# A one-block vision transformer: output laid out with tokens on partitions, and the order of TensorE's work changed in five places

**Trace summary.** How to read it: one execution, slowest core, us unless ns; L and a number is a source line. 1 busy time by engine, 2 the same in 40 slices (tenths; PEclk the granted TensorE clock), 3 DMA queues, 4 the chain that set the end, 5 groups by cost and what they waited for, 6 DMA issues and landing times. The chain is left out here.

```text
span 71.4 us, 2149 instructions
## 1 busy us (share of the span) xinstructions
PE 62.4 (87%) x890; PEld 56.0 (78%) x890; DVE 44.5 (62%) x94; ACT 38.3 (54%) x76; POOL 31.9 (45%) x44
## 2 busy tenths in 40 slices
PE   4999999999899999992969959999965899999840
PEld 3678788889799999991948839979855689999730
DVE  1000059288979849977989964368994216589970
ACT  5200005703859759673499895836660593897000
POOL 7400425898567279997994000000089089100000
PEclk9999999999999999999999999999999999999998
DMA  0999999999400000000000000000000000000044
GB/s 5 274 292 328 375 392 412 409 339 405 173 14 0 9 0 0 0 9 0 9 0 0 14 5 0 0 9 0 0 0 0 0 0 0 0 0 0 9 146 148
DMA packets 3497, 6.74 MB, mean 94 GB/s; under 512 B 400, under 2 KB 1312, under 8 KB 3488
## 3 DMA queue, kind: packets, MB, share of 16 engines
q1 hardware_dynamic: 3488, 6.60, 25.9%
HBM read 6.08 MB, written 0.52 MB: 93 GB/s over the span
## 5 line engine op out<-in xcount | busy, mean ns | idle before, releaser
L486 PE MATMUL psum<-sq_hi,mlp_t 128*128 128x256 f32 x32 | 8.1, 289 | 1.6 <-POOL sq_lo L1015 1.2
L594 ACT ACTIVATE std<-mv,eps_sb 128x1 f32<-128x1 f32 x8 | 2.2, 292 | 13.5 <-DVE mv L774 13.5
L1009 POOL TENSOR_TENSOR kqv_sb<-head_sb 128x512 f32<-128x512 f32 x3 | 3.2, 1062 | 13.5 <-ACT head_sb L720 13.5
L720 ACT ACTIVATE head_sb<-psum,fc_scale 128x256 f32<-128x256 f32 x16 | 6.5, 473 | 2.6 <-PE psum L465 2.6
L486 PE MATMUL psum<-sq_lo,mlp_t 128*128 128x256 f32 x32 | 7.8, 280 | 0.0
L486 PEld LDWEIGHTS psum<-sq_hi,mlp_t 128*128 128x128 f32 x32 | 6.0, 188 | 2.2 <-issue 2.2
L456 PE MATMUL psum<-zt_hi,fc_t 128*128 128x256 f32 x32 | 6.8, 285 | 0.3 <-ACT zt_hi L603 0.3
L770 DVE TENSOR_TENSOR h<-psum,pos_sb 128x256 f32<-128x256 f32 x4 | 1.6, 412 | 8.7 <-PE psum L305 8.7
L456 PE MATMUL psum<-zt_lo,fc_t 128*128 128x256 f32 x32 | 6.6, 279 | 0.0
L305 PE MATMUL psum<-head_sb 128*128 128x256 f32 x24 | 6.4, 431 | 0.0
L305 PEld LDWEIGHTS psum<-head_sb 128*128 128x128 f32 x24 | 5.1, 220 | 1.2 <-DMA head_sb<-head 0.5
(11 more groups left out here) (112 smaller groups left out, 169.4 us busy)
## 6 DMA issues: line engine op xcount, KB each, us to landing
head_sb<-head SPq DMA_DIRECT2D x6, 256.0 KB, 4.7
fc_sb<-w_fc SPq DMA_DIRECT2D x2, 512.0 KB, 6.7
mlp_sb<-w_mlp SPq DMA_DIRECT2D x2, 512.0 KB, 9.0
tail_sb<-tail SPq DMA_DIRECT2D x2, 384.0 KB, 5.8
out_t<-tail_sb SPq DMA_DIRECT2D x4, 128.0 KB, 1.8
pos_sb<-pos SPq DMA_DIRECT2D x1, 256.0 KB, 5.0
kqv_sb<-w_k SPq DMA_DIRECT2D x1, 256.0 KB, 6.0
kqv_sb<-w_q SPq DMA_DIRECT2D x1, 256.0 KB, 6.0
```

The source lines that it names most:

```text
L486: mm = pe.matmul(mlp_ps[f][m], w, part[:, n % RING, a, :], start=j == 0 and a == 0 and i == 0 and (m == 0 or f == 1), stop=last and a == 1 ...
L594: nc.scalar.activation(std[:, which, b:b + 1], mv[:, which, b, 1:2], ACT.Sqrt, bias=eps_sb[:, 0:1]).then_inc(std_ready, 1)
L720: nc.scalar.activation(relu[:, n % PART_RING, a, :], FCB[n][:, a * HT:(a + 1) * HT], ACT.Relu, scale=fc_scale[:, 0, m:m + 1]).then_inc(rel ...
L1009: pool.tensor_tensor(sq[:, r, :, :], relu[:, r, :, :], relu[:, r, :, :], ALU.mult).then_inc(sq_pool, 1)
```

**Starting point.**

| | before |
|---|---|
| median of 3 runs | 73.71 us (73.63 to 75.11) |
| profiled execution | 73.37 us |
| span in the trace | 71.4 us |
| TensorE busy | 62.4 us (87%), 890 products |
| VectorE busy | 44.5 us (62%) |
| ScalarE busy | 38.3 us (54%) |
| POOL busy | 31.9 us (45%) |
| mean granted clock of TensorE | 0.996 of full speed |

**Computes.**

```python
def reference(x, ...):                        # x: (32, 3, 64, 64), 512 tokens of 256
    h = tok(x)                                # patches @ W.T + b + pos_emb
    h = h + attn(layernorm(h))                # 16 heads of 16, causal with ALiBi, sequences of 16 tokens
    h = h + ffn(layernorm(h))
    return h

def bitlinear(x, w_latent):
    scale = clip(mean(abs(w_latent), axis=1, keepdims=True), 1e-05, None)
    tern = clip(round(w_latent / scale), -1, 1)
    return x @ (tern * scale).T

def ffn(x):                                   # 256 -> 1024 -> 256, rank 16
    h = bitlinear(x, w_fc) + gate * (x @ v.T @ fast_b.T @ u.T)
    r = maximum(h, 0)
    return bitlinear(r * r, w_proj)
```

**Modification.** The last product takes 128x128 tiles of the squares as the stationary side and 256 columns of the weight as the moving side, so that the output comes with tokens on partitions. The per-feature scale is then a row: two small products spread it over the partitions, beside the value-factor products, which move to just before the first projection; ScalarE copies both out of one bank. The result is a multiply from PSUM and an add (the adds of half 0 on POOL). The turns and copies of the tokens (h2_t) are gone. The value products of half 1 stand behind the scores of half 1, POOL spreads one more head of k in half 0, and the queues of ScalarE and VectorE in the feed-forward part are reordered: ReLU and square of the next step stand one step ahead, POOL squares steps 0 and 2 in place of 1, 2 and 3.

```diff
...
@@ -77,7 +77,9 @@
         mlp_sb = sb("mlp_sb", [P, KE, HID])
         u_sb = sb("u_sb", [P, KH, RANK])
         v_sb = sb("v_sb", [RANK, E + RANK])
-        vf_sb = sb("vf_sb", [P, KE, RANK])
+        side_sb = sb("side_sb", [P, KE * RANK + E])
+        vf_sb = side_sb[:, 0:KE * RANK].rearrange("p (k r) -> p k r", r=RANK)
+        scale_row = side_sb[:, KE * RANK:KE * RANK + E]
 
         ident = const_sb[:, C_ID:C_ID + P]
         duo_mask = const_sb[:, C_DUO:C_DUO + 2]
...
@@ -148,8 +149,8 @@
                                                                                   a=2)
         sq_hi = sb("sq_hi", [P, RING, 2, HT], F32R)
         sq_lo = sb("sq_lo", [P, RING, 2, HT], F32R)
-        out_sb = tail_sb[:, :, :, :].rearrange("p b k t -> p (b k t)")[:, 0:HALVES * KE * HT].rearrange(
-            "p (f m t) -> p f m t", f=HALVES, m=KE)
+        out_sb = tail_sb[:, :, :, :].rearrange("p b k t -> p (b k t)")[:, 0:BLOCKS * E].rearrange(
+            "p (b e) -> p b e", b=BLOCKS)
 
         tok_ps = [bank[b][:, 0:E] for b in range(BLOCKS)]
         zt_ps = [bank[4], bank[5]]
@@ -157,18 +158,16 @@
         k_ps = [bank[7], bank[7]]
         v_ps = [bank[0], bank[6]]
         s_ps = [psum[:, 1:3, 0:HT], psum[:, 4:6, 0:HT]]
-        vf_ps = bank[3][:, 0:KE * RANK]
+        side_ps = bank[3][:, 0:KE * RANK + E]
         y_ps = [psum[:, 0:4, 0:HT], psum[:, 4:8, 0:HT]]
         o_ps = [bank[b][:, 0:E] for b in (0, 1, 4, 5)]
         fct_ps = [psum[:, i:i + 2, :] for i in (6, 4)]
         ut_ps = [bank[0], bank[1]]
         mlpt_ps = [psum[:, i:i + 2, :] for i in (2, 6)]
         z2t_ps = [bank[2], bank[3]]
-        h2t_ps = [bank[3], bank[6]]
         low_ps = [bank[2][:, 0:HT], bank[4][:, 0:HT]]
         FCB = [bank[i] for i in (0, 1, 2, 0, 5, 1, 2, 0)]
-        mlp_ps = [[bank[7][:, m * HT:(m + 1) * HT] for m in range(KE)],
-                  [bank[3][:, 0:HT], bank[6][:, 0:HT]]]
+        mlp_ps = [bank[7][:, 0:E], bank[7][:, E:2 * E], bank[3][:, 0:E], bank[6][:, 0:E]]
 
         head_in = [sem(f"head_in{i}") for i in range(KF)]
         pos_in = sem("pos_in")
...
@@ -260,14 +257,15 @@
         sq_lo_pool, sq_lo_ready = sem("sq_lo_pool"), sem("sq_lo_ready")
         mlp_step = sem("mlp_step")
         mlp_tile = sem("mlp_tile")
-        out_ready = sem("out_ready")
+        out_scaled = sem("out_scaled")
+        out_pool, out_dve = sem("out_pool"), sem("out_dve")
 
         block = ctx.enter_context(nc.Block())
         WARM_PRODUCTS = 14
         STEPS = KH // 2
         LAST = KF - 2
         Q, K, V = 0, 1, 2
-        SQ_DVE, SQ_POOL = (0, 4, 5, 6, 7), (1, 2, 3)
+        SQ_DVE, SQ_POOL = (1, 3, 4, 5, 6, 7), (0, 2)
 
         @block.sync
         def _(sp):
@@ -291,12 +289,13 @@
             sp.dma_start(u_sb[:, :, :], u_t0).then_inc(u_in, 16)
             sp.dma_start(proj_sb[:, :, :], w_proj).then_inc(proj_in, 16)
 
-            for f in range(HALVES):
-                for m in range(KE):
-                    sp.wait_ge(out_ready, f * KE + m + 1)
-                    sp.dma_start(out_t[m * P:(m + 1) * P, f * HT:(f + 1) * HT],
-                                 out_sb[:, f, m, :]).then_inc(out_done, 16)
-            sp.wait_ge(out_done, 16 * HALVES * KE)
+            for b in range(BLOCKS):
+                if b < BH:
+                    sp.wait_ge(out_pool, b + 1)
+                else:
+                    sp.wait_ge(out_dve, b - BH + 1)
+                sp.dma_start(out[b * P:(b + 1) * P, :], out_sb[:, b, :]).then_inc(out_done, 16)
+            sp.wait_ge(out_done, 16 * BLOCKS)
 
         @block.tensor
         def _(pe):
@@ -401,12 +400,17 @@
                                        start=g == 0, stop=g == GRP - 1)
                     mm.then_inc(o_done, 1)
 
-            def fold_v():
+            def fold_v_spread_scale():
                 pe.wait_ge(v0_in, 16)
+                pe.wait_ge(mlp_scaled, 1)
                 for k in range(KE):
-                    mm = pe.matmul(vf_ps[:, k * RANK:(k + 1) * RANK], v_sb[:, k * P:(k + 1) * P], v_sb[:, E:E + RANK],
+                    pe.matmul(side_ps[:, k * RANK:(k + 1) * RANK], v_sb[:, k * P:(k + 1) * P], v_sb[:, E:E + RANK],
+                              start=True, stop=True)
+                for m in range(KE):
+                    c = KE * RANK + m * P
+                    mm = pe.matmul(side_ps[:, c:c + P], mlp_scale[:, 0, m:m + 1].broadcast_to([P, P]), ident,
                                    start=True, stop=True)
-                mm.then_inc(vf_done, 1)
+                mm.then_inc(side_done, 1)
 
             def turn_u():
                 pe.wait_ge(u_step, 5)
@@ -478,15 +482,15 @@
                 else:
                     pe.wait_ge(sq_lo_ready, SQ_DVE.index(n) + 1)
                 last = j == STEPS - 1
-                order = [(a, m) for m in range(KE) for a in range(2)] if last else \
-                    [(a, m) for a in range(2) for m in range(KE)]
-                for a, m in order:
-                    w = mlp_t[:, 2 * j + a, m * P:(m + 1) * P]
+                order = [(a, b) for b in range(BH) for a in range(2)] if last else \
+                    [(a, b) for a in range(2) for b in range(BH)]
+                for a, b in order:
                     for i, part in enumerate((sq_hi, sq_lo)):
-                        mm = pe.matmul(mlp_ps[f][m], w, part[:, n % RING, a, :],
-                                       start=j == 0 and a == 0 and i == 0 and (m == 0 or f == 1),
+                        mm = pe.matmul(mlp_ps[f * BH + b], part[:, n % RING, a, b * P:(b + 1) * P],
+                                       mlp_t[:, 2 * j + a, :],
+                                       start=j == 0 and a == 0 and i == 0 and (b == 0 or f == 1),
                                        stop=last and a == 1 and i == 1, skip_group_check=True)
-                    if last and a == 1 and m == 0:
+                    if last and a == 1 and b == 0:
                         mm.then_inc(mlp_tile, 1)
                 mm.then_inc(mlp_step, 1)
 
@@ -517,20 +521,17 @@
             query(0)
             turn(1, z, zt_ps[1], z1_ready, zt_turned)
             value(0)
-            fold_v()
             score_bias(0)
             scores(0)
             pe.wait_ge(k_copied, 1)
             key(1)
-            pe.wait_ge(vf_copied, 1)
             query(1)
-            pe.wait_ge(q_copied, 1)
-            value(1)
             pe.wait_ge(shift_ready, 1)
             pe.wait_ge(v_copied, 1)
             turn_u()
             score_bias(1)
             scores(1)
+            value(1)
             pe.wait_ge(ut_ready, 2)
             pe.wait_ge(q_copied, 2)
             values(0)
@@ -540,13 +541,14 @@
             pe.wait_ge(shift_ready, 2)
             turn_fc(1)
             pe.wait_ge(duo_ready, 3)
+            fold_v_spread_scale()
             project(0)
+            pe.wait_ge(side_copied, 1)
             turn_mlp(0)
             pe.wait_ge(fct_ready, 2)
             values(1)
             pe.wait_ge(mlpt_ready, 1)
             turn(0, z, z2t_ps[0], z2_ready, z2t_turned)
-            turn(0, h2, h2t_ps[0], h2_ready, h2t_turned)
             pe.wait_ge(duo_ready, 6)
             turn_mlp(1)
             hidden_main(0, 0, (z2t_hi,))
@@ -560,25 +562,22 @@
             hidden(0, 2)
             pe.wait_ge(relu_ready, 2)
             hidden(0, 3)
+            turn(1, z, z2t_ps[1], z2_ready, z2t_turned)
             pe.wait_ge(mlpt_ready, 2)
             mlp_out(0, 0)
-            mlp_out(0, 1)
-            pe.wait_ge(h2t_ready, 1)
-            turn(1, z, z2t_ps[1], z2_ready, z2t_turned)
-            turn(1, h2, h2t_ps[1], h2_ready, h2t_turned)
             hidden_main(1, 0, (z2t_hi,))
             low_rank(1)
             hidden_main(1, 0, (z2t_lo,))
+            mlp_out(0, 1)
+            hidden_low(1, 0)
+            hidden_main(1, 1)
+            hidden_low(1, 1)
             pe.wait_ge(relu_ready, 6)
-            hidden_main(1, 1)
-            hidden_low(1, 0)
-            hidden_low(1, 1)
+            hidden(1, 2)
             mlp_out(0, 2)
-            hidden(1, 2)
             pe.wait_ge(relu_ready, 8)
             hidden(1, 3)
             mlp_out(0, 3)
-            pe.wait_ge(h2t_ready, 2)
             mlp_out(1, 0)
             mlp_out(1, 1)
             mlp_out(1, 2)
@@ -679,7 +678,6 @@
             query_copy(0)
             copy_out(zt_hi[1][:, :, :], zt_ps[1][:, :], zt_turned, 2, zt_hi_ready)
             value_copy(0)
-            copy_out(vf_sb[:, :, :], vf_ps.rearrange("p (k r) -> p k r", r=RANK), vf_done, 1, vf_copied)
             nc.scalar.activation(table_junk[:, :], eps_sb[:, :], ACT.Exp)
             mlp_sums(0)
             key_copy(1)
@@ -688,15 +686,16 @@
             query_copy(1)
             for i in range(2):
                 copy_out(u_t[:, i * 512:(i + 1) * 512], ut_ps[i], ut_turned, i + 1, ut_ready)
+            mlp_sums(1)
             value_copy(1)
-            mlp_sums(1)
             exponentials(1)
             duo_rows(0)
```

(85 more changed lines are left out.)

**After the run.** The kernel now needs 3.7% less time.

The changed kernel takes 71.16 us (median of 4 runs, 70.99 to 71.68), the kernel before 74.15 us (73.63 to 75.11); the ratio is 0.963, with an interval of 0.953 to 0.974. The profiled executions took 71.15 and 73.37 us, with spans of 69.4 and 71.4 us.

The account below looks back on a forecast made before the run. The prediction took TensorE, busy 87% of the span, to bound most of the program's second half. Its terms, -0.7 x 0.6 - 1.3 + 0.6 with a little of an early 0.5 us, gave about -1.2 us: 72.5 us, range 71.2 to 73.7.

Parts of the forecast that it names:

- The end: Results behind the last tiles: one operation becomes a multiply and an add of about 414 ns each, twice: +0.6 us.
- The stop in the value products: TensorE's 1.43 us stop in half 0's value products: shrinks or goes if short instructions follow too closely; 0.7 us credited, chance 0.6.
- The term of 0.42 us in the sum: Credit for the stop in half 0's value products, entered in the sum as -0.7 x 0.6 (chance that the stop goes).
- the row sum: VectorE's row sum, claimed to bind next, with the longer ScalarE queue, once the stop in half 0's value products shrinks.
- ScalarE's longer queue: ScalarE's queue, longer by a 0.5 us copy of the side bank (estimate), claimed to bind next once the stop shrinks.
- The value-factor products out of the way: Small products (0.61 us) moved off the scores' way: 0.5 us early, little surviving; with scale-row products, projection wait overrun about 0.3 us.
- The second stretch: TensorE's idle stretch around the squares and token turns: turns go, waits are exchanged for another; net about -1.3 us at last product.
- 1.2 us of turns: TensorE's time turning the tokens in the second stretch, claimed to go entirely.
- 1.6 us of waits: TensorE's waits in the second stretch for low parts of squares, 1.2 us on POOL and 0.4 us on VectorE, claimed exchanged.
- a wait of about 1.4 us for half 1's normalised tokens: New TensorE wait in the second stretch, about 1.4 us, since half 1's standard deviations now come after two squares.

**Why the prediction was right in its direction and short in its size.**

**Main cause.** The time fell because TensorE stands idle less, through two reorderings and not through the work that the new layout takes away. The order of the three queues in the second half of the feed-forward part brings 1.9 us: the stretch from the first hidden product to the last output product took 24.39 us before and 22.47 us after, 22.48 us with the new order alone in the old kernel, and 24.35 us with the old order in the new one. The value products of half 1 behind the scores bring another 0.8 to 1.0 us: moved alone they took 0.83 us off the front (the time from the first turn to the hidden products, 31.39 us before), and put back in the changed kernel they cost 0.96 us (31.20 us, against 30.24). The end gave back 0.7 us.

**The direction and the outcome.** The forecast was 72.5 us with 71.2 to 73.7; the time was 71.16 us, at the low edge. The weight of 0.38 on "faster by over 2%" was too small for a ratio of 0.963.

**The stop in the value products.** TensorE stopped for 1.43 us in the value products of half 0, right behind a group of short score products. The forecast had this stop shrink, if it comes from short instructions following too closely, and gave 0.7 us at a chance of 0.6. The mechanism is borne out: with the long products in between the stop is 0.36 to 0.37 us in two traces and too short for the profile to name in three others; with them put back it is 1.64 us. The term of 0.42 us in the sum was too small, since the move measured 0.83 to 0.96 us. What came after the stop took nothing back, neither the row sum nor ScalarE's longer queue: from the end of the stop to the hidden products are 10.48 us before and 10.42 us with the value products moved alone.

**The value-factor products out of the way.** Of about 0.5 us that this was to gain early, little was to survive, and little did: with the value products put back the front was 0.19 us shorter than before. TensorE came to the stop 0.70 us earlier; the stop was 0.21 us longer, and the stretch behind it, with the products for the scale row, 0.30 us longer.

**The second stretch.** This is the step that failed. The forecast took 1.2 us of turns and 1.6 us of waits away and put in a wait of about 1.4 us for half 1's normalised tokens, because their deviations come after two squares: net -1.3 us (the terms add up to -1.4). Measured were -1.9 us, and all three terms were off. First, the new wait is smaller. The deviations were ready in time, and the normalisations took 410 ns each, not the 940 and 1400 ns that they took before beside POOL; the turn followed TensorE's own work with no wait that the profile names, and the wait that came was 0.95 us, one step later, for the low part. With POOL kept busy at that place the normalisations took 600 and 940 ns and the stretch was 0.73 us longer. Second, the turns were credited but are worth nothing here: with the old order their removal brought 0.04 us, and with the new order keeping them cost 0.01 us. They ran where TensorE would have waited; a busy engine is not for that reason the one whose work counts. (Half of the 1.2 us, the turns of half 0 at 43.06 us, lies ahead of this stretch; there, too, the changed kernel shows no gain, with 10.78 us from the end of the stop to the hidden products against 10.48.) Third, the old waits cost more than the 1.6 us counted. A wait of 0.34 us for ScalarE's copy was left out, and a stop costs more than the wait that is named: at the one of 1.23 us the starts of two products lie 1.51 us apart, where they otherwise follow at 0.12 us. By estimate from such gaps, the stops cost 2.8 us in this stretch before, 1.3 us with the new order alone and 1.6 us in the changed kernel, where a longer wait has taken the place of the turns; the rest of the 1.9 us lies in smaller gaps. The net came out nearer than its terms, and that is luck.

**The end.** The forecast of +0.6 us came out as +0.68 us, but its reason is only half the story. The last result did come 0.75 us later behind the last product. Yet without the second operation behind the last tiles the end came just 0.08 us sooner: the four stores are issued one behind the other, and there the second waits for POOL's add until 65.82 us and the others follow at 0.47 us each. That a faster add for half 0 would shorten the end was not tried.

**What stays open.** The medians differ by 3.0 us, the two traced executions by 2.2 us and their spans by 2.0 us. The executions of the kernel before spread over 1.5 us, those of the changed kernel over 0.7 us. Why the longest executions of the kernel before are longer was not seen: a part may come from TensorE's clock, as the last section says, but one took 74.48 us at a mean clock of 1.0. Which of the moves within the new order bring the 1.9 us is open, but for the 0.73 us that POOL's idle time at the normalisations is worth. Nor was the order alone together with the move of the value products tried in the old layout; by the two runs (1.9 and 0.8 us, without the 0.7 us at the end) it should be no slower than the changed kernel, by estimate.

**What to carry to other kernels.**

Test a change that bundles a new layout and a new order as a two by two table: here the order had all of the 1.9 us of the second stretch and the layout none, although the layout was what took work away. Take the duration of an operation from a row in which its neighbours do what they will do in the new place; the same normalisation was read here at 410, 600, 940 and 1400 ns. Work that runs in a wait is free until the wait is gone, so ask of each saved microsecond which wait it will lengthen.

**What the runs showed of the hardware.**

**TensorE stops at one place of its queue when it comes there early.** The 128 score products and the 128 value products are 256 instructions each with their weight loads, and a group of scores took 1.79 us. The transfers from 28 to 34 us (GB/s in 40 slices of 0.15 us; then queue, packets, MB, share of the engines) show one piece of 0.02 MB (16384 bytes) on the queue of instructions, before:

```profile
GB/s 0 0 0 0 0 0 0 0 0 0 0 0 0 0 0 0 0 0 0 0 0 0 0 109 0 0 0 0 0 0 0 0 0 0 0 0 0 0 0 0
q8 instruction: 1, 0.02, 1.0%
```

and with the value products moved alone:

```profile
GB/s 0 0 0 0 0 0 0 0 0 0 0 0 0 0 0 0 0 0 109 0 0 0 0 0 0 0 0 0 0 0 0 0 0 0 0 0 0 0 0 0
q8 instruction: 1, 0.02, 1.0%
```

It starts at 31.51 us (slice 24) and 30.74 us (slice 19), both near the end of the second scores, and the stops end at 33.80 and 33.10 us, 2.3 and 2.4 us later. All eight traces agree in two things. The stop, or where the profile names none the widest gap of this part (0.2 to 0.3 us between starts), lies behind the 468th product that the trace has of TensorE, whatever order the products ahead of it have. And the next product starts 2.3 to 2.9 us after such a piece begins. So the place fits a border between two pieces of the instruction stream, and the length fits a wait for the second piece: two groups of short products in a row bring TensorE to the border before the piece is there, and 1.6 us of long products between them cover the wait. No run changed the transfer itself, so that it is this wait is inferred. The Trainium skill ("Runtime: NRT & Kernel Launch", section "Instruction fetch mechanics") says that an engine's instructions come in blocks of 16 KiB, 256 instructions, through its own queue. The size in the trace agrees; the page calls the cost mostly hidden, and here up to 1.71 us were not.

**VectorE and POOL slow one another.** The normalisation took 410 ns with POOL idle and 600 to 1400 ns beside it. A square of 128x512 on VectorE took 1.53 us where POOL's own square ran (1.08 us), and 0.69 us elsewhere. POOL's low part of a square took 1.51 us where VectorE's ran ahead of it, and 1.26 to 1.30 us elsewhere. The Trainium skill ("SBUF — State Buffer", section "Who interferes with whom") says that a VectorE instruction with two inputs in SBUF contends with a POOL instruction that reads SBUF, that one in a mode with two ports contends with POOL as well, and that in this mode whichever comes second is blocked for the whole instruction of the first. The trace agrees in the direction, for the square, which has two inputs in SBUF, and for the normalisation; in which mode the normalisation ran it does not show.

**The clock can fall behind a stop.** In the execution traced with the new order alone, the stop was 1.71 us, and 1.0 us after the products had resumed, at 35.26 us, TensorE fell to half of its clock (the 1.2 GHz level) and stayed there until about 38.7 us, though it was busy. The columns of these windows rows are the stretch, its length, the busy time of TensorE, its weight loads, VectorE, ScalarE and POOL, then the granted clock:

```profile
35.00:36.00 1.00, 1.00 (x33) 0.91 (x16) 0.96 (x2) 0.66 (x2) 1.00 (x2) 0.63 0.06 16
36.00:38.00 2.00, 2.00 (x11) 2.00 (x10) 1.53 (x3) 1.64 (x3) 1.82 (x4) 0.50 0.00 0
```

The sixteen turns of the first weight took 3.62 us there in place of 1.97, and the mean clock of this execution was 0.976 of full speed. In the traced execution with the value products put back the stop was 1.64 us, and the clock stayed at 1.0. The mean clocks of all executions on record point the same way: of the 28 of the three kernels whose trace has a stop of 1.43 us or more, six have 0.973 to 0.977, which is about what one such fall gives (half the clock from 35.26 to about 38.7 us makes 0.976 of this span of 70.7 us); of the 26 of the other kernels none is below 0.988. That the stop brings the fall about was not shown.
